# Angle matmuls that read one head's 32 key rows instead of a zero-padded copy of 128

### What is the reference?

```python
# x: (16, 512, 128); 16 heads of 8; 5 frequencies; all float32
x = x + 0.5 * ffn(layernorm(x))
h = layernorm(x)
q, k, v = (heads of h @ W.T + b)                       # (B, H, L, 8) each
sim = einsum('bhid,bhjd->bhij', q, k) / sqrt(8) / (abs(temperature) + 0.1)
scores = sum over f of alpha[h, f] * sin(2*pi * sim / freq[f] + phi[h, f])
w = sigmoid(scores); w = w / (sum(w, -1) + 1e-10)
out = layernorm(einsum('bhij,bhjd->bhid', w, v) @ Wo.T + bo)
x = x + out
x = x + 0.5 * ffn(layernorm(x))
```

### What was edited?

The matmuls of the angles take as stationary operand the 32 partitions of their head directly from `ks`, where VectorE wrote the split keys, and as moving operand the same 32 partitions of `q_r`. `k_r`, its memset, its 256 DMAs and their semaphores are gone; TensorE waits for VectorE's negated key parts instead of for the copies.

```diff
-        k_r = sb("k_r", [P, QPH, 2, G, L], F32R)
...
-            def k_sides(i, q):
-                sp.wait_ge(b_ks, i * NQ + q + 1)
-                alone(sp, "sync")
-                for g in range(G):
-                    rows_g = slice(R * g, R * (g + 1))
-                    sp.dma_start(k_r[rows_g, q % QPH, :, g, :].bitcast(F32), ks[rows_g, q % QPH, :, :].bitcast(F32)).then_inc(b_kr[q % QPH][g], 16)
...
-                    ni, nh = (i, 1) if half == 0 else (i + 1, 0)
-                    if not (half == 1 and last):
-                        for q in range(QPH * nh, QPH * (nh + 1)):
-                            k_sides(ni, q)
...
                     if f == 0 and s % SETS_PER_SINE == 0:
-                        pe.wait_ge(b_kr[slot][g], (b * HALVES + half + 1) * 16)
+                        pe.wait_ge(b_ks, b * NQ + half * QPH + slot + 1)
                     for t in range(SETS_PER_SINE):
                         block_at = (s % SETS_PER_SINE) * SETS_PER_SINE + t
                         keys = slice(P * block_at, P * (block_at + 1))
                         o = ps[:, (s % SETS) * SETS_PER_SINE + t, :]
-                        nc.tensor.matmul(o, k_r[:, slot, 0, g, keys], q_r[:, slot, f, :], start=True, stop=False)
-                        mm = nc.tensor.matmul(o, k_r[:, slot, 1, g, keys], q_r[:, slot, f, :], start=False, stop=True)
+                        side = slice(R * g, R * (g + 1))
+                        nc.tensor.matmul(o, ks[side, slot, 0, keys], q_r[side, slot, f, :], start=True, stop=False)
+                        mm = nc.tensor.matmul(o, ks[side, slot, 1, keys], q_r[side, slot, f, :], start=False, stop=True)
                     mm.then_inc(b_t, 1)
...
-            nc.gpsimd.memset(k_r[:, :, :, :, :].bitcast(F32), 0.0).then_inc(s_ones, 1)
```

More of the change, by code:

```diff
@@ L221, in build @@
         b_ks = sem("b_k_negated")
-        b_kr = [[sem(f"b_k_side_ready_{slot}_{g}") for g in range(G)] for slot in range(QPH)]
         b_qr = sem("b_q_sides_ready")
@@ L430, in row @@
                         store_reciprocals(i)
-            sp.wait_ge(s_ones, 5)
+            sp.wait_ge(s_ones, 4)
             sp.dma_start(spread_row(den_d, 0), ones[:, 0:H * L // P]).then_inc(b_rst, 16)
-            for q in range(QPH):
-                k_sides(0, q)
             for j in range(NS):
@@ L663, in _ @@
             nc.gpsimd.memset(v_s[:, :, :, HD:], 0.0).then_inc(s_ones, 1)
-            nc.gpsimd.memset(k_r[:, :, :, :, :].bitcast(F32), 0.0).then_inc(s_ones, 1)
-            pool.wait_ge(s_ones, 4)
+            pool.wait_ge(s_ones, 3)
             nc.gpsimd.memset(v_s[:, :, :, HD:HD + 1], 1.0).then_inc(s_ones, 1)
@@ L829, in make_tables @@
                 then_wait(nc.vector.tensor_scalar(bs[:, :, :], s_tab[:, :, :], cst[:, C_QB:C_QB + 1], None, ALU.mult))
-                dve.wait_ge(s_ones, 5)
+                dve.wait_ge(s_ones, 4)
                 nc.vector.tensor_copy(itemp[:, 0:1], itemp[:, 1:2]).then_inc(s_tables, 1)
```

### Where does the old version spend its time?

How to read it: one execution, slowest core, us unless ns; L and a number is a source line. 1 busy time by engine, 2 the same in 40 slices (tenths; PEclk the granted TensorE clock), 3 DMA queues, 4 the chain that set the end, 5 groups by cost and what they waited for, 6 DMA issues and landing times.

```text
span 3213.7 us, 45267 instructions
## 1 busy us (share of the span) xinstructions
PE 2960.8 (92%) x13457; PEld 2189.4 (68%) x13457; DVE 3062.8 (95%) x2868; ACT 3069.0 (95%) x3222; POOL 114.7 (4%) x153
## 2 busy tenths in 40 slices
PE   6899999999999999999999999999999999999968
PEld 4666677666666776666677666667766666677646
DVE  5899999999999999999999999999999999999967
ACT  7899999999999999999999999999999999999966
POOL 4100000000000000000000000000000000000025
PEclk8899999999999999999999999999999999999975
DMA  3100000000000000000000000000000000000043
GB/s 123 60 20 17 18 9 11 20 17 20 17 20 8 10 20 17 20 17 20 15 3 20 17 20 17 20 16 8 13 17 20 17 20 17 9 11 16 17 107 106
DMA packets 50341, 77.33 MB, mean 24 GB/s; under 512 B 13935, under 2 KB 14966, under 8 KB 50038
## 3 DMA queue, kind: packets, MB, share of 16 engines
q1 hardware_dynamic: 50038, 73.68, 9.5%
HBM read 22.19 MB, written 17.89 MB: 12 GB/s over the span
## 4 chain that ended last, share of the span: by engine, by line
PE 66%; ACT 22%; issue 8%; DVE 2%; POOL 1%; DMA 0%; SPq 0%; ACTq 0%; DVEq 0%; POOLq 0%
PE ps L598 31%; PE ps L599 31%; ACT acc L753 10%; ACT sins L745 9%; PE ps L612 2%; ACT acc L705 1%; ACT L753 1%; DVE acc L960 1%; PE ps L519 1%; PE ps L534 1%; PE ps L651 1%; ACT L745 1%; POOL sins L672 0%; PE ps L525 0%; DVE sins L837 0%
## 5 line engine op out<-in xcount | busy, mean ns | idle before, releaser
L745 ACT ACTIVATE sins<-ps 128x1024 f32<-128x1024 f32 x2560 | 2354.5, 1247 | 49.1 <-PE ps L599 48.7
L598 PE MATMUL ps<-q_r,k_r 128*128 128x512 f32 x5120 | 2009.6, 392 | 23.7 <-ACT sins L745 11.6
L599 PE MATMUL ps<-q_r,k_r 128*128 128x512 f32 x5120 | 2003.0, 391 | 0.0
L960 DVE SCALAR_TENSOR_TENSOR acc<-acc,ratio,sins 128x2048 f32<-128x2048 f32 x768 | 1748.5, 2346 | 0.0
L598 PEld LDWEIGHTS ps<-q_r,k_r 128*128 128x128 f32 x5120 | 962.2, 188 | 293.5 <-issue 46.6
L599 PEld LDWEIGHTS ps<-q_r,k_r 128*128 128x128 f32 x5120 | 963.9, 188 | 197.9 <-issue 1.9
L960 DVE SCALAR_TENSOR_TENSOR acc<-sins,ratio 128x2048 f32<-128x2048 f32 x256 | 590.7, 2349 | 61.1 <-ACT sins L745 53.4
L753 ACT ACTIVATE acc<-acc,alpha_s 128x2048 f32<-128x2048 f32 x256 | 488.4, 1990 | 0.4
L612 PE MATMUL ps<-acc,v_s 128*32 128x512 f32 x2048 | 248.9, 629 | 35.3 <-ACT acc L753 34.7
L919 DVE SCALAR_TENSOR_TENSOR q_r<-xq,bs,hi_r 128x512 fp32r<-128x512 f32 x320 | 233.5, 746 | 0.0
L612 PEld LDWEIGHTS ps<-acc,v_s 128*32 128x32 f32 x2048 | 62.2, 116 | 225.3 <-issue 131.5
(11 more groups left out here) (96 smaller groups left out, 876.2 us busy)
## 6 DMA issues: line engine op xcount, KB each, us to landing
k_r<-ks SPq DMA_DIRECT2D x256, 128.0 KB, 2.5
acc<-in_L_attn_x SPq DMA_DIRECT2D x16, 256.0 KB, 2.8
x_scratch<-acc SPq DMA_DIRECT2D x16, 256.0 KB, 2.9
hT_scratch<-acc SPq DMA_DIRECT2D x16, 256.0 KB, 3.0
hT<-hT_scratch SPq DMA_DIRECT2D x16, 256.0 KB, 2.7
oT_scratch<-o_sb SPq DMA_DIRECT2D x256, 16.0 KB
acc<-oT_scratch SPq DMA_DIRECT2D x16, 256.0 KB, 2.8
sins<-rden_scratch SPq DMA_DIRECT2D x16, 256.0 KB, 4.3
```

Source lines behind the costliest of these rows:

```text
L598: nc.tensor.matmul(o, k_r[:, slot, 0, g, keys], q_r[:, slot, f, :], start=True, stop=False)
L599: mm = nc.tensor.matmul(o, k_r[:, slot, 1, g, keys], q_r[:, slot, f, :], start=False, stop=True)
L745: act.activation(sins[:, m % SINS, at:at + SETS_PER_SINE * L].rearrange("p (t l) -> p t l", l=L), ps[:, (s % SETS) * SETS_PER_SINE:(s % SE ...
L960: ins = nc.vector.scalar_tensor_tensor(out=acc[:, unit, :], in0=before, scalar=ratio[:, h, f - 1:f], in1=sins[:, m % SINS, :], op0=ALU.mul ...
```

### How long did it take before?

| | |
|---|---|
| time, median of 3 | 3215.68 us |
| span of the profiled execution | 3213.7 us |
| TensorE matmul busy | 2960.8 us (92%) |
| TensorE weight load busy | 2189.4 us (68%) |
| VectorE busy | 3062.8 us (95%) |
| ScalarE busy | 3069.0 us (95%) |
| GpSimd busy | 114.7 us (4%) |
| granted TensorE clock, 60 us inside a half (1420 to 1480) | 1.00 |
| granted TensorE clock, 90 us of about one half (1414 to 1505) | 0.96 |
| first to last table load ahead of the sines, 32 halves | 110.2 to 2993.6 us |
| chain that ended last: L598 and L599 (angles) | 31% and 31% |
| chain: L753 (sigmoids) and L745 (sines) | 10% and 9% |
| DMA issues `k_r<-ks` | 256, 128.0 KB each, 2.5 us to landing |
| GpSimd's memset of `k_r` at the start | 6.93 us, from 2.23 us on |
| GpSimd's idle time after its memsets | 3.34 us, until VectorE's L854 |

### What happened to the run time?

The kernel now needs 22.7% more time.

The changed kernel takes 3944.37 us (median of 4 runs, 3937.2 to 3953.95) against 3216.27 us before (4 runs): ratio 1.227, 95% interval 1.2247 to 1.2293. It is 728 us slower. The profiled execution took 3939.37 us, its span is 3937.6 us.

What follows compares the result with a forecast made beforehand. The prediction took ScalarE's sines as the limit, with TensorE almost level. From 3215.7 us it took 3 us for the key copies and 0 for the memset, giving 3212.7 us; it predicted 3212 us, range 3190 to 3260 us.

Steps and rivals of the forecast that it cites:

- a matmul over 32 partitions streams its columns at the pace of one over 128: Angle matmuls: same number, 512 columns and order, expected to stream at the same pace over 32 partitions as over 128.
- ScalarE has no room, and a slower TensorE shows almost at once: Angles and sines: ScalarE at 0.92 us per sine, TensorE 0.91 us per set; a faster TensorE would only wait.
- Where the head changes, matmuls in two row strips of the array overlap for at most one matmul (0.23 us), hidden behind the sines: Every eighth angle matmul: possible overlap, at most 40 x 0.23 = 9 us of TensorE time per half, hidden.
- The copies are off the path but for 3 us at the start of the attention: Key copies leaving the DMA queue: one 4.5 us TensorE wait at the attention's start, counted as 3 us gained.
- The other side that was named: Angle matmuls using a quarter of the rows: clock 1.2 GHz, set 1.82 us, about 5200 us; no chance of its own.
- The milder other side: Angle matmuls: 40 strip changes at 0.1 us add 4 us per half, 3 visible, about 3300 us; no own chance.

### Why was the prediction wrong?

The main cause: under matmuls that span 32 of the array's 128 rows TensorE is granted 1.2 GHz here instead of 2.4, although it is busy without a gap (10.00 of 10 us), and at that clock it, and no longer ScalarE, sets the pace. With only the two operands cut to 32 partitions, and all copies and waits of the kernel before in place, the kernel took 3958.11 us at a clock of 0.50 inside a half; with 128 rows and the copies taken out of the loop it took 3220.81 us at 1.00, beside 3220.69 us for the kernel before on the same chip. Open is which part of the 32 rows counts: in the kernel before the keys are zero in 96 rows, but the queries fill all 128, and every run cut both operands together.

- **The step that failed: a matmul over 32 partitions streams its columns at the pace of one over 128.** At one clock it does: in the first microseconds of a half of the changed kernel, still at 1.00, the matmuls start 0.23 us apart (1502.45, 1502.67, 1502.90, 1503.14), as before. Then the clock falls and they start 0.43 us apart; the sum had no term for that. The Trainium skill, "TensorE: Matmul & The Clock Gate", section "Why this matters for your kernels", says that a matmul with K=32 takes the time of one with K=128; the trace agrees only clock for clock. The same page, section "Part 1: The HAM clock gate", calls 1.2 GHz the state of an idle or cold array; here the trace differs, TensorE busy in 10.00 of 10 us at 0.50, so the measurement decides.
- **ScalarE has no room, and a slower TensorE shows almost at once.** Held. Before, four sets of angles (16 matmuls, for four sines) cost ScalarE 3.68 us and TensorE 3.64; after the change they take 4.89. Of 20 x 1.21 = 24 us per half 22.7 show (each of the 32 halves of the attention grew from 93.0 to 115.7 us on average), and 32 x 22.7 = 726 us is nearly all of the measured 728.
- **Where the head changes, matmuls in two row strips of the array overlap for at most one matmul (0.23 us), hidden behind the sines.** Missed in size and in place. With every head reading the same 32 rows, so that the strip never changes, the kernel took 5091.19 us at the same clock of 0.50, so the overlap is worth 1147 us, or 0.97 us per change, 2.3 matmuls (of 0.43 us) instead of 1. At the low clock TensorE is the limit, so none of it is hidden. The Trainium skill, "TensorE: Matmul & The Clock Gate", section "Part 3: Packing small matmuls", says that small matmuls placed in different 32-row tiles of the array run concurrently; the trace agrees, with two matmuls of the changed kernel starting 0.02 us apart (1409.47 and 1409.49), where with the strip fixed they start 0.43 us apart.
- **The copies are off the path but for 3 us at the start of the attention.** Held, as far as it can be read. Taking them out of the loop and leaving the first 8 gave a ratio of 1.0007 (0.9995 to 1.0018). For the first 8 the two traces serve: from the first split of the keys to the first sine it is 11.3 us in the kernel before and 7.3 us in the changed one, so about 4 us were gained there, beside 728 lost.
- **The other side that was named: the clock falls to 1.2 GHz, about 5200 us.** The mechanism was the right one, but it got no chance of its own (0.37 for every slowdown together) and lay outside the range of 3190 to 3260 us, and its time left out the overlap. Where the overlap was taken away, 5091.19 us came out, 2% below that sum; with it, 3944.37 us.
- **The milder other side, that each change of row strip costs TensorE 0.1 us**, has the wrong sign at this clock: each change gains 0.97 us.

### What carries over to other kernels?

A matmul that pads its contraction with zeros is not wasted if the padding keeps TensorE at 2.4 GHz: here the kernel with 128 rows, three quarters of them zero keys, takes 18% less time than the one with 32 (3216.27 against 3944.37 us), and the copies that the padding needs cost nothing measurable in the loop, and some 4 us once at its start. Before cutting the rows of a long run of matmuls, read how close TensorE is to limiting the stretch (here 3.64 us of TensorE against 3.68 us of ScalarE per four sets of angles), and look at the granted clock of the result in windows, not only at the matmul count. If small row strips are used all the same, let neighbouring matmuls change strip: with a change every eighth matmul that was worth 36 us in each of the 32 halves (3944.37 against 5091.19 us).

### What did the runs show of the hardware?

- The granted clock followed the rows that the angle matmuls span: 1.00 in the windows inside a half with 128 rows, 0.50 with 32 (with or without copies, with or without changes of strip), and with 64 rows either, for whole halves at a time, 5 of 32 at 0.50. Whether the rows of the keys or those of the queries count, and what decides with 64, stays open.
- Once at 0.50 it stayed there through some 90 us of uninterrupted 32-row matmuls (1506 to 1594 us of the changed kernel), and came back between 1600 and 1610, under projections and attention matmuls over 128 rows.
- The attention matmuls, 128 rows by 32 columns with four side by side, ran at 1.00 in the changed kernel (1496 to 1500 us).
- Where the strip changed every eighth matmul, two series of matmuls ran together for longer than one matmul: at 1.2 GHz 16 matmuls took 4.89 us instead of 6.83.
